# Four conditioned transformer layers on eight cores: rows turned by TensorE, later weights in pieces, unread products ahead of waits

### What does this kernel compute?

```python
ada = silu(c) @ W_ada + b_ada        # shift, scale, gate, twice
h = norm(x) * (1 + scale_msa) + shift_msa
q, k, v = split(h @ W_qkv + b_qkv)   # 16 heads of 9
o = softmax(q * 9**-0.5 @ k.T) @ v
x = x + gate_msa * (o @ W_proj + b_proj)
h = norm(x) * (1 + scale_mlp) + shift_mlp
x = x + gate_mlp * (gelu(h @ W1 + b1) @ W2 + b2)   # layer 2: top 2 of 4 experts
```

### What does the change do?

`rows_k` of layer 0 and of the last tile of every layer become `turn_k` (TensorE transposes into PSUM, VectorE copies out); `rows_q` of layer 0 become `turn_q` (ScalarE copies out); `max_rows` of tile 0 become `turn_max` (ScalarE copies out). They use the banks of the scores, the key scores and ScalarE's bank. Layer 1's weights are loaded at the start by SyncE's queue; layer 2's in eight pieces between GpSimd's steps of layer 1; layer 3's in two. The modulation's tail weights get 128 rows (zeros beyond 17). `unread` is filled: products that nobody reads stand ahead of steps for which the plan sees idle time. The table of priorities has other numbers.

```diff
+ROWS_K_BY_TENSOR = {(0, t) for t in range(NT)} | {(l, NT - 1) for l in range(LAYERS)}
+ROWS_Q_BY_TENSOR = {(0, t) for t in range(NT)}
+MAX_BY_TENSOR = {(l, 0) for l in range(LAYERS)}
+def carried(kind, l, t, *rest):
+    by_tensor = {"rows_k": ROWS_K_BY_TENSOR, "rows_q": ROWS_Q_BY_TENSOR, "max_rows": MAX_BY_TENSOR}[kind]
+    return ({"rows_k": "turn_k", "rows_q": "turn_q", "max_rows": "turn_max"}[kind] if (l, t) in by_tensor else kind,
+            l, t, *rest)
...
+    "turn_k": (("PE", 0.5), ("DVE", 0.7)), "turn_q": (("PE", 0.5), ("ACT", 1.0)), "turn_max": (("PE", 0.28), ("ACT", 0.5)),
...
-for l, at in enumerate((8.5, 15.0, 17.0, 75.0)):
+for l, at in enumerate((8.5, 15.0, 22.0, 95.0)):
...
 HEAD_START = {
-    "mods": -8.3, "gate": -4.8, "fc1_last": -20.8, "fc1_a": 24.8, "fc2": 12.2, "pv": -15.7, "oT": 28.7,
...
+    "gate": -4.8, "fc1_last": -42.2, "fc1_a": 27.0, "fc2": 0.3, "pv": -40.2, "oT": 39.4, "max_split": 24.4,
...
 def build(nc, a, out):
     order, begun = plan()
-    unread = {}
+    unread = unread_products(order["PE"], begun)
...
-        ada_rest = sb("ada_tail", [ONE + 1, LAYERS - 1, 6 * C])
+        ada_rest = sb("ada_tail", [P, LAYERS - 1, 6 * C])
...
+        def load_piece(queue, l, n, pieces=2 * NT):
+            width = W[l]["main"].shape[1] - 3 * C
+            cols = slice(3 * C + n * width // pieces, 3 * C + (n + 1) * width // pieces)
+            queue.dma_start(W[l]["main"][:, cols], a[f"main{l}"][:, cols]).then_inc(w_in[l], 16)
...
             load_ada_half(sp, 0, 0)
-            load_ada_tail(sp, 0)
             sp.wait_ge(tails_cleared, 1)
             load_qkv(sp, 0)
             sp.dma_start(small[:], a["small"]).then_inc(small_in, 16)
+            sp.wait_ge(ada_cleared, 1)
+            load_ada_tail(sp, 0)
             load_ada_half(sp, 0, 1)
             load_ada(sp, 1)
+            load_rest(sp, 0)
+            sp.wait_ge(tails_cleared, 2)
+            load_qkv(sp, 1)
+            load_rest(sp, 1)
             load_ada(sp, 2)
-            load_rest(sp, 0)
...
-                    two(ps[:, ACTB, 0:3 * C], sB[:, 0], sB[0:ONE + 1, 1], ada[l][:, cols],
+                    two(ps[:, ACTB, 0:3 * C], sB[:, 0], sB[:, 1], ada[l][:, cols],
...
+                if kind in ("turn_k", "turn_q"):
+                    t, s = step[2:]
+                    _, q_parts, k_parts, _ = projected(l, t)
+                    if kind == "turn_q":
+                        bank = turned_bank(KEY_BANKS, KEYB, key_read, *step)
+                        warm(bank, step)
+                        pe.wait_ge(q_split, no("split_q", l, t) + 1)
+                        parts, turned_rows = q_parts, key_psum
+                    else:
+                        bank = turned_bank(MAX_BANKS, MAXB, max_read, *step)
+                        warm(bank, step)
+                        pe.wait_ge(k_split, no("split_k", l, t) + 1)
+                        parts, turned_rows = k_parts, max_psum
+                    for i in range(SPAN):
+                        last = pe.transpose(halves(bank)[:, i * P:(i + 1) * P], parts[:, s * SPAN + i], identb[:])
+                    last.then_inc(turned_rows, 1)
+                if kind == "turn_max":
+                    t, part, g = step[2:]
+                    take(ACT_BANK, act_read, *step)
+                    warm(ps[:, ACTB], step)
+                    pe.wait_ge(max_split, no("max_split", *step[1:]) + 1)
+                    for i in range(G):
+                        last = pe.transpose(halves(ps[:, ACTB])[:, i * P:(i + 1) * P], q_parts4[t][:, g * G + i], identb[:])
+                    last.then_inc(max_turned, 1)
...
+                if kind == "turn_q":
+                    t, s = step[2:]
+                    bank = use(KEY_BANKS, *step)
+                    act.wait_ge(key_psum, bank + 1)
+                    act.activation(q_rows[:, s * SPAN:(s + 1) * SPAN, tile_cols(t)],
+                                   halves(ps[:, KEYB + bank % 2]).rearrange("p (h c) -> p h c", h=SPAN),
+                                   ACT.Copy).then_inc(key_read, 1)
+                if kind == "turn_max":
+                    t, part, g = step[2:]
+                    act.wait_ge(max_turned, no(*step) + 1)
+                    if part == LATE and t < PARTED[l]:
+                        act.wait_ge(key_psum, use(KEY_BANKS, "exp", l, t, g, EARLY - 1) + 1)
+                    act.activation(queries_with_max(l, t, slice(g * G, (g + 1) * G)),
+                                   halves(ps[:, ACTB])[:, 0:G * P].rearrange("p (h c) -> p h c", h=G),
+                                   ACT.Copy).then_inc(act_read, 1)
...
+            dve.memset(ada_rest[:], 0.0).then_inc(ada_cleared, 1)
...
+                if kind == "turn_k":
+                    t, s = step[2:]
+                    n = use(MAX_BANKS, *step)
+                    dve.wait_ge(max_psum, n + 1)
+                    dve.tensor_copy(k_rows[l % 2][:, s * SPAN:(s + 1) * SPAN, tile_cols(t)],
+                                    halves(ps[:, MAXB + n % 2]).rearrange("p (h c) -> p h c", h=SPAN)).then_inc(max_read, 1)
...
                 if step == ("split_q", 0, NT - 1):
                     preset()
-                    for m in range(1, LAYERS - 1):
-                        signal(pool.memset(W[m]["tail"][:], 0.0), tails_cleared, m + 1)
-                        load_qkv(pool, m)
-                        load_rest(pool, m)
-                        if m == 1:
-                            pool.wait_ge(mods_psum, max(no("mods", 0, i) for i in range(2)) + 1)
-                            load_ada(pool, LAST)
+                    signal(pool.memset(W[MOE]["tail"][:], 0.0), tails_cleared, 3)
+                    load_qkv(pool, MOE)
+                    pool.wait_ge(mods_psum, max(no("mods", 0, i) for i in range(2)) + 1)
+                if step in (("var", 0, 0, 1), ("var", 0, 1, 1)):
+                    load_ada_half(pool, LAST, step[2])
+                    if step[2] == 0:
+                        load_ada_tail(pool, LAST)
+                if kind == "head_var" and l == RMS:
+                    load_piece(pool, MOE, step[2])
+                if kind == "head_rstd_q" and l == RMS:
+                    load_piece(pool, MOE, NT + step[2])
                 if step == ("head_rstd_q", 1, NT - 1):
                     pool.wait_ge(mlp_psum, no("fc2", 0, NT - 1, 0) + 1)
                     load_qkv(pool, LAST)
-                    load_rest(pool, LAST)
+                if kind == "var" and l == RMS and step[3] == 1 and step[2] in (1, 2):
+                    pool.wait_ge(mlp_psum, no("fc2", 0, NT - 1, 0) + 1)
+                    load_piece(pool, LAST, step[2] - 1, 2)
```

More of the change, by code:

```diff
@@ L137 @@
 INPUTS_AT = {("qkv", 0, 0): 9.0, **{("var", 0, t, 0): 7.2 for t in range(NT)}}
-for l, at in enumerate((8.5, 15.0, 17.0, 75.0)):
+for l, at in enumerate((8.5, 15.0, 22.0, 95.0)):
     INPUTS_AT |= {("mods", l, 0): at, ("mods", l, 1): at + 2.0 * (l == 0)}
 HEAD_START = {
-    "mods": -8.3, "gate": -4.8, "fc1_last": -20.8, "fc1_a": 24.8, "fc2": 12.2, "pv": -15.7, "oT": 28.7,
[L143 to L146, removed]
+    "gate": -4.8, "fc1_last": -42.2, "fc1_a": 27.0, "fc2": 0.3, "pv": -40.2, "oT": 39.4, "max_split": 24.4,
+    "xT": 34.5, "split_k": 2.7, "table": -12.2, "pv_one": -36.6, "head_var": 36.4, "max_early": 4.0, "max_rows":
+    -26.5, "logits": -27.6, "rows_q": -6.6, "fc1_b": 17.4, "pv_three": 17.7, "rows_k": -2.0, "max_late": 2.7,
+    "turn_early": -76.8, "add": 2.1, "fc2_a": -31.3, "turn_max": -25.6, "heads_k": 6.6, "exp": -5.0, "route":
+    9.5, "heads_q": -29.0, "scale_early": -9.3, "qkv_tail": -2.2, "turn_k": -2.1, "split_q": -15.0, "proj":
+    -5.1, "share": 35.4, "max": -0.6,
 }
@@ L166 @@
 HELD = {
-    "ACTB": (1, {"oT": "ACT", "xT": "ACT", "fc1_last": "ACT", "mods": "ACT"}),
+    "ACTB": (1, {"oT": "ACT", "xT": "ACT", "fc1_last": "ACT", "mods": "ACT", "turn_max": "ACT"}),
     "DVEB": (1, {"turn_out": "DVE", "turn_early": "DVE", "turn_late": "DVE",
@@ L170 @@
     "WIDE": (1, {"qkv": None, "fc1_a": None}),
-    "MAXB": (2, {"max": "DVE", "max_early": "DVE", "max_late": "DVE"}),
-    "KEYB": (2, {"exp": "ACT"}),
+    "MAXB": (2, {"max": "DVE", "max_early": "DVE", "max_late": "DVE", "turn_k": "DVE"}),
+    "KEYB": (2, {"exp": "ACT", "turn_q": "ACT"}),
 }
 FREES = {"fc2": "DVEB", "qkv_tail": "WIDE", "fc1_b": "WIDE"}
-IN_TURN = {"max": "DVE", "max_early": "DVE", "max_late": "DVE", "exp": "ACT", "var": "POOL"}
+IN_TURN = {"max": "DVE", "max_early": "DVE", "max_late": "DVE", "turn_k": "DVE", "exp": "ACT", "turn_q": "ACT", "var": "POOL"}
 def dependencies():
@@ L219, in chain_pre @@
         also((("xT", l, t, 0), "PE"), following("projected", (tail, "PE")))
-        put(qkv, xT, following("rows", last(("rows_k", l, t, SPANS - 1)), 2),
-            following("queries", last(("rows_q", l, t, SPANS - 1)), 2) if queries else None)
+        put(qkv, xT, following("rows", last(carried("rows_k", l, t, SPANS - 1)), 2),
```

(44 more changed lines are left out.)

### Where does the old version spend its time?

How to read it: one execution, slowest core, us unless ns; L and a number is a source line. 1 busy time by engine, 2 the same in 40 slices (tenths; PEclk the granted TensorE clock), 3 DMA queues, 4 the chain that set the end, 5 groups by cost and what they waited for, 6 DMA issues and landing times.

```text
span 504.7 us, 10140 instructions; the slowest of 8 cores (491.1 to 504.7 us)
## 1 busy us (share of the span) xinstructions
PE 387.8 (77%) x3838; PEld 257.7 (51%) x3838; DVE 277.8 (55%) x871; ACT 242.6 (48%) x479; POOL 106.7 (21%) x121
## 2 busy tenths in 40 slices
PE   3887720499999667299999867899999997888655
PEld 1232310257666434156766543556868886664424
DVE  6335910387884438188775437897376254336420
ACT  1223210267678325047777425467868871514422
POOL 4325800000073566100020321000000072202000
PEclk9997665599999877669999887899999999896957
DMA  7176994322143435941135542721101024021400
GB/s 179 55 142 112 184 118 124 93 44 32 23 74 55 83 69 86 117 84 34 22 64 75 85 84 47 112 53 23 22 14 22 12 44 83 1 43 33 79 15 7
DMA packets 101160, 33.43 MB, mean 66 GB/s; under 512 B 99062, under 2 KB 100100, under 8 KB 100968
## 3 DMA queue, kind: packets, MB, share of 16 engines
q1 hardware_dynamic: 100104, 27.06, 32.0%
q0 software_dynamic: 1008, 5.72, 6.2%
HBM read 8.57 MB, written 0.07 MB: 17 GB/s over the span
## 4 chain that ended last, share of the span: by engine, by line
PE 51%; DVE 21%; DMA 14%; ACT 6%; issue 4%; SPq 3%; POOL 1%; DVEq 0%; ACTq 0%; POOLq 0%
DVE mx L1064 9%; PE ps L749 9%; DMA q_early<-q_parts 8%; PE ps L750 7%; PE ps L812 7%; PE ps L871 6%; PE ps L796 6%; PE ps L786 5%; DMA k_rows<-k_parts 4%; PE ps L882 4%; PE ps L884 4%; SPq L701 3%; DMA q_rows<-q_parts 2%; PE ps L745 1%; DVE q_parts L1078 1%
## 5 line engine op out<-in xcount | busy, mean ns | idle before, releaser
L904 ACT ACTIVATE probs<-ps 128x512 f32<-128x512 f32 x208 | 116.3, 592 | 113.3 <-PE ps L796 109.6
L1064 DVE TENSOR_REDUCE mx<-ps 128x1 f32<-128x512 f32 (+1 forms) x208 | 127.0, 643 | 32.0 <-PE ps L786 30.6
L786 PE MATMUL ps<-k_rows,q_rows 96*128 96x512 bf16 (+1 forms) x208 | 77.9, 411 | 18.0 <-DVE mx L1064 15.8
L1254 POOL TENSOR_TENSOR rstd<-var,half 128x1 f32<-128x1 f32 x29 | 16.0, 552 | 299.9 <-DVE var L1131 243.1
L812 PE MATMUL ps<-probs,v_unit 128*10 128x128 f32 x1664 | 63.1, 290 | 3.1 <-ACT probs L904 3.1
L749 PE MATMUL ps<-hT,main 128*128 128x128 f32 (+1 forms) x250 | 53.7, 298 | 6.2 <-ACT hT_tail L926 5.4
L796 PE MATMUL ps<-q_early,k_rows 128*128 128x128 bf16 x256 | 30.7, 265 | 35.3 <-DMA q_early<-q_parts 33.0
L796 PE MATMUL ps<-q_rows,k_rows 128*128 128x128 bf16 x576 | 48.6, 219 | 2.7 <-ACT probs L904 1.3
L750 PE MATMUL ps<-hT_tail,tail 128*128 128x128 f32 (+1 forms) x250 | 50.1, 284 | 0.0
L812 PEld LDWEIGHTS ps<-probs,v_unit 128*10 128x10 f32 x1664 | 40.5, 95 | 17.0 <-issue 7.1
L796 PEld LDWEIGHTS ps<-q_rows,k_rows 128*128 128x128 bf16 x576 | 38.1, 98 | 17.8 <-ACT probs L904 7.4
(11 more groups left out here) (165 smaller groups left out, 492.6 us busy)
## 6 DMA issues: line engine op xcount, KB each, us to landing
main<-in_main POOLq DMA_DIRECT2D x1, 2666.0 KB, 35.9
main<-in_main POOLq DMA_DIRECT2D x2, 720.0 KB, 9.2
ada<-in_ada SPq DMA_DIRECT2D x6, 216.0 KB, 5.8
q_rows<-q_parts SPq DMA_TRANSPOSE x62, 3.1
main<-in_main SPq DMA_DIRECT2D x1, 720.0 KB, 6.5
main<-in_main POOLq DMA_DIRECT2D x3, 216.0 KB, 4.4
k_rows<-k_parts SPq DMA_TRANSPOSE x32, 3.3
q_early<-q_parts SPq DMA_TRANSPOSE x32, 2.5
```

The lines of the kernel that those rows point to most:

```text
L786: pe.matmul(bank[:, 0:width], q_rows[0:MROW, h, tile_cols(t)], keys[0:MROW, h, 0:width], start=True, stop=True).then_inc(max_psum, 1)
L904: act.activation(flat(probs[:, n % RING]), ps[:, KEYB + bank % 2], ACT.Exp).then_inc(key_read, 1)
L1064: dve.tensor_reduce(mx[:, t, part, step[3]:step[3] + 1], scores[:, 0:width], AX.X, ALU.max).then_inc(max_read, 1)
L1254: signal(pool.tensor_tensor(rstd[:, step[3]], var[:, step[3]], half[:], ALU.pow), rstd_ready, n + 1)
```

### How fast was the old version?

| | before |
|---|---|
| median of 3 runs | 503.85 us (497.58 to 507.38) |
| profiled execution, its own time | 506.48 us |
| its span, slowest core (7) | 504.7 us (cores 491.1 to 504.7) |
| granted TensorE clock, mean, by core | 0.855 to 0.872 |
| TensorE busy / VectorE / ScalarE / GpSimd | 387.8 / 277.8 / 242.6 / 106.7 us |
| chain of waits, by engine | PE 51%, DVE 21%, DMA 14%, ACT 6%, issue 4%, SyncE's queue 3% |
| hardware DMA queue, share of 16 engines | 32.0% |

### Did it help?

Change in run time: -8.9%.

The kernel after takes 456.28 us (median of 4 runs, 454.27 to 457.30) against 505.62 us of the kernel before on the same chip (median of 4 runs, 497.58 to 513.63). Some runs fall in a slower state with a lower clock, two of those four among them, so ratios and differences from here on are of the other runs alone: 456.3 against 500.7 us, ratio 0.911, interval 0.900 to 0.922, some 45 us less. The forecast was 466 us, range 447 to 484.

The account below looks back on a forecast made before the run. The prediction took TensorE as busiest (388 of 505 us, 51% of the chain), with two stretches bound by transfers. Its sum: 504 - 32 (waits) + 15 (transposes, modulation tail) - 12 (clock) - 9 (hops, order) = 466 us, range 447 to 484.

Parts of the forecast that it names:

- The waits, 33.0 and 9.7 us: TensorE's waits for the parted tile's turned maxima and layer 1's last-tile key rows: about 11 us left, 32 us won.
- The estimate of 1.2 us for a turn: Each of nine waits becomes a turn of four to eight products and one copy, some 1.2 us.
- The transposes, 26 to 36 us of TensorE's time: 304 transposes of 128x128 at 84 to 120 ns of busy time each add 26 to 36 us of TensorE work.
- 14 us of them would lengthen the path: Of the added transpose work, 14 us was put on the path; later turns lie mostly in idle time.
- sixteen turns were counted on top: Sixteen turns stand in the first layer's projection, where TensorE is already busy 23.75 of 30 us.
- The unread products and the clock, 12 us: In three slow-clock stretches, 66 us of TensorE work would take 12 us less at a clock of 0.9.
- Shorter hops and the new order, 9 us: Shorter row hops elsewhere in the kernel and the reordered queues were counted as 9 us won.
- 17 us for the turns (32 won, 14 and 1 lost): Waits won 32 us; transposes put 14 us on the path, the later modulation tail at the start 1 us.
- The other side: Transposes and unread products fill an already binding TensorE, clock gains nothing, layer-2 pieces stall layer 1's transfers: about 498 us.

### Why the forecast of 466 us held, and where its sum was off

**What made the kernel faster.** The main cause is that the transposes of the first layer and of the parted tile's maxima no longer wait on the DMA engines. In the kernel before, TensorE stood 33.0 us for turned maxima, 22.7 us of it at once, while weight loads, a single one of 2.7 MB among them, kept the DMA engines busy. With the turns by TensorE alone, and loads, priorities and unread products as before, the kernel took 467.2 us against 505.2: 38 us, where the whole change won some 45. The granted clock rose with the stall's going and the denser work, from 0.855 to 0.872 over the cores to 0.922 to 0.939; how much of the 38 us is the wait and how much the faster products was not taken apart. With the new loads alone, all transposes by DMA, it took 478.9 us against 503.0, because that also takes the loads out of the way: the longest wait for turned maxima fell to 2.5 us. The two remove the same stall, so they don't add: with the turns and the rest of the change in place, putting the old loads back cost nothing that can be measured (457.8 us against 456.3). The turns do more than remove the stall: with all transposes by DMA and everything else new the kernel took 476.2 us, some 20 more. A likely reason is the shorter hop (by TensorE it is 1.2 us from a turn's start to the first key scores, where a DMA transpose took 2.5 us from issue to landing), but the hops were not isolated from what fills them.

**The waits, 33.0 and 9.7 us, of which 11 us were to remain: right, a little low.** Left after are 3.9 us for a key-row tile still turned by DMA, and 1.3 us for the copies of turned maxima, so some 37.5 us went where 32 were counted. The estimate of 1.2 us for a turn was met by the turned maxima.

**The transposes, 26 to 36 us of TensorE's time: right in size, 26.8 us. That 14 us of them would lengthen the path, with nothing to set against them, was the step that missed.** TensorE was busy 23.75 of 30 us in the first layer's projection, and sixteen turns were counted on top. But that busy time was slow rather than dense: at a clock of 0.77, with 432-column products that took 806 ns on average over the kernel (753 after without unread products, 622 with them). These are the 30 us in two kernels without unread products, first with the new loads and all transposes by DMA, then with everything of the change but the unread products (columns: us, busy time and count of TensorE, its weight loads, VectorE, ScalarE and GpSimd, then the granted clock, the DMA share and GB/s):

```profile
30.00:60.00 30.00, 23.18 (x62) 8.70 (x65) 18.56 (x50) 6.35 (x17) 14.83 (x24) 0.61 0.67 122
30.00:60.00 30.00, 26.06 (x256) 17.48 (x256) 25.96 (x80) 18.54 (x35) 14.04 (x23) 0.89 0.06 15
```

With the turns, 194 more products fit in for 2.9 us more of busy time, and the clock is 0.89 instead of 0.61 (0.89 on all cores against 0.60 to 0.76). Over the whole kernel, the turns alone took 26.7 us of TensorE, while its other work fell from 387.8 to 354.9 us. With the new loads alone it stayed at 386.9 us. So the rise of the clock that went with the turns more than paid for them. No run isolates what the transposes cost at a given clock.

**The unread products and the clock, 12 us: mis-sized and put down to the wrong thing.** Without the unread products the kernel takes 461.8 us, so they are worth some 5 us, for 30.9 us of TensorE's time. The mean clock rose from about 0.86 to 0.93 without them and to about 0.975 with them. Most of the clock came with the turns; with the new loads alone, where the long stall is gone too, it was 0.866 to 0.899. The Trainium skill, "TensorE: Matmul & The Clock Gate", section "HAM oscillation — how this bites in real kernels", describes waits for DMA that pull TensorE back to its lower clock. The trace of before agrees: these are stretches of the kernel before, on core 7 (columns as above).

```profile
80.00:85.00 5.00, 0.00 (x0) 0.00 (x0) 0.00 (x0) 0.00 (x0) 0.00 (x0) 0.50 0.39 156
85.00:90.00 5.00, 0.00 (x0) 0.00 (x0) 0.00 (x0) 0.00 (x0) 0.00 (x0) 0.50 0.12 48
90.00:95.00 5.00, 0.01 (x1) 0.04 (x2) 0.02 (x1) 0.00 (x0) 0.00 (x0) 0.50 0.15 65
95.00:100.00 5.00, 5.00 (x44) 2.72 (x44) 3.67 (x16) 1.91 (x4) 0.00 (x0) 0.51 0.55 128
```

In the wait the clock is at its lower level, and the first 5 us of full work after it run at 0.51 too.

**Shorter hops and the new order, 9 us.** Turns alone with old loads and priorities took 467.2 us; with new loads and priorities, without unread products, 461.8. Some 5 us are thus the order's and the loads' together: with the turns alone TensorE still waited 10.0 us for DMA in the first layer.

**The sum.** The forecast had 17 us for the turns (32 won, 14 and 1 lost), 12 for the unread products and 9 for the rest, 38 together. Put in one after the other, the runs give 38, 5.5 and 5, some 49 us from the 505.2 us beside the turns alone, and some 45 from the 500.7 us beside the kernel after. The turns were taken at less than half of their worth and the other two at about twice theirs. That the total came within 10 us of the measured time is in part luck, as these errors have opposite signs.

**The other side, pieces of layer 2's weights stalling layer 1.** It did not happen: layer 1 is 108.2 us long after and 118.5 before, and the waits for DMA in it are the single 3.9 us. Layer 2 became 3.7 us longer, which the forecast didn't see.

**What stays open** is how the turns' gain divides between rows and maxima. With the new loads and no unread products, rows alone took 477.8 us, maxima alone 488.0 us (519.1 us before a modulation step was moved out of their bank's way), both 461.8 us. Each change of the set makes the planner lay out another order, from priorities set for the full set, so these figures hold order and turn together. A run with the order held fixed was not made.

### What carries over to other kernels?

Before a small transpose on the path is blamed or a big load is cut, look at what shares the DMA engines in the stretch where the wait is: moving either one out of the way took the same stall away, and with the transposes moved, moving the loads too was worth nothing that could be measured. Work added to an engine in a stretch whose busy time is slow rather than dense can cost less than its own busy time: 194 more products took 2.9 us more here, as the granted clock rose with them from 0.61 to 0.89. And an undo in a kernel whose order comes from a planner undoes the order too: check which step holds a bank before a longer time is read as a price of the hardware.

### What did the runs show of the hardware?

- A DMA transpose of four 128x128 bf16 blocks, 2.5 us from issue to landing at the median, took 32.75 us on the chain of the kernel before (core 7). GpSimd's queue had issued layer 1's 0.7 MB some 6 us before it, and issued the 2.7 MB load 0.9 us after it. The longest wait of TensorE for turned maxima was 11.0 to 22.7 us over the cores. The share of the loads alone may not explain it: the DMA engines' busy share was down to 0.39, 0.12 and 0.15 in the last 15 us of the wait (80 to 95 us), while 48 to 156 GB/s still moved. The 2.7 MB load landed 35.9 us after its issue, so it and the transpose were under way together. Which descriptor held the transpose is not shown.
- ScalarE copies eight turned blocks, 128x1024 bf16, out of PSUM in 1.01 us, four in 0.60 us; VectorE copies eight in 0.68 us.
- The granted clock between 30 and 60 us is 0.60 to 0.76 over the cores with rows turned by DMA and the new loads (0.56 to 0.77 in the kernel before), and 0.83 to 0.89 with rows turned by TensorE, in kernels without unread products (23.18 and 24.11 us busy on the cores shown by the page): transposes on TensorE went with a higher clock there.
